# AdaLN block on eight cores: modulation folded into the projection weights, rows transposed by DMA, layer norm block by block

## Chip, cores and metric

The kernel runs on all 8 cores of one Trainium2 chip; each core computes one of the 8 batch elements (4096 rows of 1024 floats), and nothing is exchanged between cores. The metric is the device time of the slowest core, in microseconds (us).

## The reference, cut to what matters

```python
h = _layernorm(x, axis=-1) * (1 + ca) + sa          # sa, ca: one row of 1024 per batch element
z = h @ in_proj_w                                    # 1024 -> 2080 columns
z = causal depthwise conv of 4 taps over the rows of z (zeros before row 0) + conv_b
x_val = z[..., :1024];  x_gate = silu(z[..., 1024:2048]);  s_raw = z[..., -32:]
p_w = exp(clip(score_scale * s_raw, -20, 20)) * time_weight
re, im = cumsum(p_w * poly(x_val) * (cos, sin)(x_val * theta)) / cumsum(p_w), normalized
x = x + ga * ((re @ W_re + im @ W_im) * x_gate @ out_proj_w)
h = _layernorm(x, axis=-1) * (1 + cb) + sb
x = x + gb * ffn(h)                                  # two quantized linear layers with a gelu between
```

## The kernel before, in words

**Setup** computes the modulation rows (16 loads `wmh` of `wmod`, each with 12 matmul passes into `psR`), loads the projection weights as bf16 (`win_bf`, eight slices of 128 rows by 2080 columns, by GpSimd's queue), multiplies `out_proj_w` by ga (`wout_bf`, through two staging buffers `wo_st`), clamps two rows and writes them to DRAM. The last memsets of VectorE raise `pre_v`, on which every engine waits before stage A.

**Stage A** is the attention half. A core's rows are cut into 8 tiles of 512 rows (`t`), and a tile's work into 8 rounds (`oc` = 0 to 7, four heads each); `g = 8t + oc`. Every engine runs one hand-written list over `g` from -3 to 68, and pieces of different `g` are in flight together. "Round 3" below is the stretch in which VectorE runs the scan of `oc` = 3. In one round:
- TensorE: `ap_w(g-1)` (`psYa`, and `psQ` from the squares `sq`), `ap_gc(g+2)` (the gate's convolution as four fp32 matmuls into `psZg`), `ap_rp`, `ap_z(g+3)` and `ap_zg(g+3)` (the projection, eight matmuls each).
- ScalarE: `aa_sincos(g+1)`, `aa_gate(g+2)` (waits for `ap_gc`), `aa_phi(g+2)` (four `phi` and `pol`), `aa_z(g+3)` (copies of `psZv`, `psZg`), `aa_sq(g)` (waits for the scan; `ap_w(g)` waits for it).
- VectorE: `av_r`, `av_conv(g+2)`, `av_scan(g)` (two products, the scan `So`, a sum), `av_poly(g+2)` (waits for `pol`), `av_yg(g-1)`.
- GpSimd: `ag_halo(g+3)` and `ag_carry(g)`, copies of a few columns.
- SyncE: `a_diag(g+3)`, the 256 KB matrix `dg` for `ap_gc(g+3)`.

The previous tile's output is mixed in: `av_sarg` in round 0, `ap_sr`/`av_u` in rounds 1 and 2, the output projection `ap_o` with `av_res` in rounds 3 and 4. `ap_sr` and `ap_o` write the two banks `psX`.

The next tile's input is made in this order: SyncE loads four row blocks of 128 rows (`x_sb`, round 0). ScalarE takes sum and sum of squares of each block, 2.5 us a block, two blocks in round 2 and two in round 3 (`aa_stat`). VectorE computes mean and rstd of the four blocks together and writes four normalized blocks `xn_bf` in round 4 (`av_ln`). In round 5 TensorE transposes them (32 transposes, `ap_t`) into `psX`, and ScalarE moves them in eight steps to `h_bf`, times `1 + ca` plus `sa` (`aa_hf`). Then TensorE projects the 32 score columns into `psZv` (`ap_zs`), ScalarE copies them (`aa_zs`), and only then `ap_z` may write `psZv`. `av_pw`, `aa_pw` and `av_den` work on these columns in round 6, ahead of the scan.

**Then** the feed-forward weights are quantized (here called stage W) and **stage B** runs the feed-forward half over 32 row blocks. Stage B moves its quantized rows with transposing transfers (`q1f<-q1h`, 128x1024 of two bytes, and `q2f<-q2h`, 128x4096).

## Time and profile before

| | us |
|---|---|
| median of 3 runs (lowest, highest) | 2760.88 (2676.41, 2818.34) |
| the profiled execution, its own time | 2673.61 |
| its span on the slowest core, core 4 (all cores 2660.5 to 2671.6) | 2671.6 |
| setup and first tile's input, to the first scan | 227.5 |
| stage A from the first scan to the last | 1278 |
| stage B from about 1790 | 882 |

Busy over the span: TensorE 78%, VectorE 73%, ScalarE 54%, GpSimd 19%. The span is counted from the first instruction of the core to its last; the stage times are read from the timeline. In a timeline row the first number is the start, the second the length, and brackets hold the idle time of that engine before it and what ended it. "SPq" is SyncE's queue issuing a transfer. The granted clock is TensorE's: 1.0 is 2.4 GHz and 0.5 is 1.2 GHz.

### The profile page before, as it was taken

Reading aid. Unit: us, or ns where it says so; the run is one execution under the profiler, and the core shown is the slowest. Engines: PE = TensorE matmul, PEld = TensorE weight load, DVE = VectorE, ACT = ScalarE, POOL = GpSimd, SP = SyncE. Lnnn points to the kernel's source line nnn. Section 1 sums busy time; section 2 is a strip of 40 time slices with the busy share of each in tenths; the row PEclk is TensorE's granted clock in tenths of the full one; section 3 lists DMA queues with packets and bytes.
Section 4 is the critical chain, followed back from the end, with each engine's and each line's share of the span. In section 5 each row is a group of like instructions: output and inputs, shape, how many; then the busy total and the mean of one; then the engine's idle time right before and its main releaser. Section 6 shows DMA issues by size and latency. Waiting matters only on the chain.

```text
span 2671.6 us, 30329 instructions; the slowest of 8 cores (2660.5 to 2671.6 us)
## 1 busy us (share of the span) xinstructions
PE 2076.5 (78%) x8344; PEld 904.4 (34%) x8490; DVE 1962.4 (73%) x2152; ACT 1435.5 (54%) x1614; POOL 517.1 (19%) x1242
## 2 busy tenths in 40 slices
PE   5837688778787888878779620239999999999998
PEld 0213233333333333333334200014444444444443
...
GB/s 247 287 33 43 13 77 27 60 48 44 76 28 61 48 44 76 28 61 48 44 44 28 48 219 250 145 20 76 103 76 93 82 80 98 76 95 79 87 84 59
DMA packets 221236, 216.06 MB, mean 81 GB/s; under 512 B 172760, under 2 KB 172889, under 8 KB 216846
## 3 DMA queue, kind: packets, MB, share of 16 engines
...
## 4 chain that ended last, share of the span: by engine, by line
PE 53%; DVE 17%; ACT 9%; DVEq 6%; issue 6%; DMA 4%; ACTq 2%; SPq 2%; POOLq 0%; POOL 0%
PE psO L1457 17%; PE psH L1442 16%; DVE So L631 5%; PE psZg L897 4%; PE psQ L929 3%; DVE SC L619 3%; PE psX L956 3%; PE psR L283 2%; PE psZv L878 2%; DMA wst<-w1T 2%; DVEq L608 2%; ACT sq L794 2%; DVE cv L597 2%; ACT hbf L721 2%; PE psZg L889 2%
## 5 line engine op out<-in xcount | busy, mean ns | idle before, releaser
L1442 PE MATMUL psH<-w1q,q1f 128*128 128x512 bf16 x2007 | 452.1, 383 | 63.1 <-ACTq L1418 33.0
L1457 PE MATMUL psO<-w2q,q2f 128*128 128x512 bf16 x2007 | 447.4, 381 | 9.5 <-DMA q2f<-q2h 7.4
L1416 ACT ACTIVATE h_act<-psH 128x1024 bf16<-128x1024 f32 x128 | 131.1, 1024 | 534.9 <-DVEq L1338 529.8
L1442 PEld LDWEIGHTS psH<-w1q,q1f 128*128 128x128 bf16 x2048 | 201.6, 99 | 308.5 <-issue 71.3
L631 DVE TENSOR_TENSOR_SCAN So<-mask,psm 128x2063 bf16<-128x2063 bf16 x64 | 285.3, 4458 | 14.3 <-issue 14.1
L1457 PEld LDWEIGHTS psO<-w2q,q2f 128*128 128x128 bf16 x2048 | 201.2, 98 | 250.8 <-issue 11.3
L897 PE MATMUL psZg<-zg,dg 128*128 128x512 f32 x512 | 254.1, 641 | 11.3 <-POOLq L491 11.3
L487 POOL COPY zv<-halo 128x3 f32<-128x3 f32 x64 | 28.8, 451 | 1193.9 <-ACT zg L748 1193.9
L929 PE MATMUL psQ<-sq,gs_sb 128*32 128x512 bf16 x512 | 163.9, 478 | 118.1 <-ACT sq L794 117.0
L1334 DVE SCALAR_TENSOR_TENSOR psH<-psH,cB,b1B 128x1024 f32<-128x1024 f32 x128 | 165.1, 1290 | 35.9 <-PE psH L1442 27.0
L1342 DVE TENSOR_REDUCE cB<-h_act 128x1 f32<-128x1024 bf16 x128 | 156.1, 1220 | 24.4 <-issue 24.4
L775 ACT ACTIVATE phi<-cv,th_sb 128x512 int32<-128x512 f32 x256 | 163.0, 709 | 0.1
L597 DVE SCALAR_TENSOR_TENSOR cv<-zv,wcv_sb,cv 128x512 f32<-128x512 f32 x192 | 144.1, 750 | 23.2 <-POOLq L491 13.4
L619 DVE TENSOR_TENSOR SC<-SC,g_bf 128x4096 bf16<-128x4096 bf16 x64 | 146.7, 2292 | 14.9 <-issue 14.7
L897 PEld LDWEIGHTS psZg<-zg,dg 128*128 128x128 f32 x512 | 99.5, 206 | 149.5 <-issue 149.5
L1165 POOL TENSOR_SCALAR cB<-cB 128x1 f32<-128x1 f32 x192 | 138.5, 721 | 33.6 <-issue 33.6
L1419 ACT ACTIVATE junk<-h_act 128x1024 bf16<-128x1024 bf16 x128 | 135.3, 1057 | 12.8
L762 ACT ACTIVATE SC<-phi 128x2048 bf16<-128x2048 int16 x64 | 122.3, 1911 | 31.0 <-PE psYa L922 28.3
L791 ACT ACTIVATE sq<-So 128x2048 bf16<-128x2048 bf16 x64 | 122.6, 1916 | 17.9 <-DVEq L634 14.8
L878 PE MATMUL psZv<-hbf,win 128*128 128x512 bf16 x450 | 113.2, 394 | 23.6 <-ACT cs L732 15.0
L765 ACT ACTIVATE SC<-phi 128x2048 bf16<-128x2048 int16 x64 | 121.3, 1896 | 15.2 <-DVE phi L589 15.2
L919 PE MATMUL psYa<-SC,bd_sb 128*128 128x256 bf16 x512 | 76.4, 299 | 67.9 <-DVE SC L635 67.9
...
## 6 DMA issues: line engine op xcount, KB each, us to landing
...
dg<-gdiag SPq DMA_DIRECT2D x64, 256.0 KB, 2.9
xr<-x SPq DMA_DIRECT2D x64, 256.0 KB, 6.3
xmid<-xr SPq DMA_DIRECT2D x64, 256.0 KB, 2.5
...
```

The source lines that it names most:

```text
L597: e.scalar_tensor_tensor(out=two(cv_sb[b][:]), in0=dei(zv_sb[b][:, d:d + T]), scalar=wcv_sb[:, oc * 4 + d:oc * 4 + d + 1], in1=two(cv_sb[b ...
L619: e.tensor_tensor(out=sc, in0=sc, in1=g_bf[b][:].unsqueeze(1).broadcast_to([128, 8, T]), op=ALU.mult)
L631: e.tensor_tensor_scan(out=So[b][:, 0:8 * SL - 1], data0=mask[:, 1:8 * SL], data1=psm[:, 1:8 * SL], initial=0.0, op0=ALU.mult, op1=ALU.add)
L775: i = e.activation(out=phi[:, m * T:(m + 1) * T], in_=cv_sb[b][:], func=AF.Copy, scale=col(th_sb, oc * 4 + m))
L878: i = e.matmul(psZv[:], win_bf[fc][:, oc * 128:(oc + 1) * 128], h_bf[fc][:], start=(fc == 0), stop=(fc == 7))
L897: i = e.matmul(psZg[:], dg_sb[G % 2][:, d * 128:(d + 1) * 128], zg_sb[G % 2][:, d:d + T], start=(d == 0), stop=(d == 3))
L929: i = e.matmul(psQ[K:2 * K, :], gs_sb[:, oc * K:(oc + 1) * K], sq[:, k * T:(k + 1) * T], start=(oc == 0 and k == 0), stop=(oc == 7 and k = ...
L1165: e.tensor_scalar(out=col(c, tmp2), in0=col(c, dst), scalar1=col(c, dst), scalar2=col(c, tmp), op0=ALU.mult, op1=ALU.mult)
L1334: e.scalar_tensor_tensor(out=slot(u, p), in0=slot(u, p), scalar=col(cB[u % 4], 13), in1=b1B[:, p * D:(p + 1) * D], op0=ALU.mult, op1=ALU.add)
L1342: e.reduce_max(out=col(cB[u % 4], 28 + p), in_=h_act[:, p * D:(p + 1) * D], axis=AX, apply_absolute_value=True)
L1442: i = e.matmul(ph, q1f[:, fc * 128:(fc + 1) * 128], w1q[:, fc * FF + n0:fc * FF + n0 + 512], start=(fc == 0), stop=(fc == 7))
L1457: i = e.matmul(ph, q2f[:, fc * 128:(fc + 1) * 128], w2q[:, fc * D + nn * 512:fc * D + (nn + 1) * 512], start=(fc == 0), stop=(fc == 31))
```

## The change

- `1 + ca` is multiplied into `win_bf` in setup (eight VectorE operations), and `sa` is projected once: 136 matmuls of two columns (`sa` as a high and a low bf16 part) after the twelfth `wmh` load. The result goes into the convolution's bias, and its negative into the halo that stands before row 0.
- The normalized blocks are transposed by SyncE's DMA queue (`a_turn`), straight from `xn_bf` to `h_bf`. `h_bf` exists twice, one copy per parity of the tile, so tile t+1 is written while tile t is read. `ap_t`, `aa_hf`, the identity matrix and their waits on `psX` are gone.
- Layer norm goes block by block (`u` = 4t + block). `aa_stat` takes one block in each of rounds 7, 0, 1, 2; mean and rstd are nine one-column GpSimd operations a block (`ag_ln`); VectorE normalizes one block after the scan of each of rounds 0 to 3 (`av_xn`). `x_sb` and `xn_bf` have two buffers in place of four.
- The score columns go to the free 32 partitions of `psQ`, at the end of round 4. `av_pw` moves to the end of round 5 and `av_den` to the end of round 6. The product with the decay slope moves to GpSimd (`ag_tw`, round 3), which saves one VectorE operation.

The core of the diff:

```diff
                 e.tensor_copy(out=gaB[:], in_=psB[:])
-                e.drain()
+                e.drain().then_inc(v_ga, 1)
+                e.reduce_sum(out=wsum[:],
+                             in_=wcv_sb[:].rearrange("p (c d) -> p c d", d=4), axis=AX)
+                e.wait_ge(p_zb, 1)
+                e.reduce_sum(out=nzb[:],
+                             in_=psB[:, 0:2 * NC17].rearrange("p (c r) -> p c r", r=2),
+                             axis=AX)
+                e.drain()
+                e.tensor_tensor(out=wsum[:], in0=wsum[:], in1=nzb[:], op=ALU.mult)
+                e.drain()
+                e.tensor_tensor(out=cbv_sb[:], in0=cbv_sb[:], in1=wsum[:], op=ALU.add)
+                e.tensor_scalar(out=nzb[:], in0=nzb[:], scalar1=-1.0, scalar2=None,
+                                op0=ALU.mult)
+                for fc in range(8):
+                    e.tensor_scalar(out=win_bf[fc][:], in0=win_bf[fc][:],
+                                    scalar1=col(ca1_c, fc), scalar2=None, op0=ALU.mult)
...
+                    if n == 11:
+                        e.wait_ge(v_ga, 1)
+                        e.wait_ge(d_win, 128)
+                        for oc in range(NC17):
+                            w = CHUNK[oc]
+                            for fc in range(8):
+                                mm = e.matmul(psB[0:w, 2 * oc:2 * oc + 2],
+                                              win_bf[fc][:, oc * 128:oc * 128 + w],
+                                              sa2[:, 2 * fc:2 * fc + 2],
+                                              start=(fc == 0), stop=(fc == 7))
+                        mm.then_inc(p_zb, 1)
...
-            h_bf = [sb(f"hbf{i}", (128, T), BF16, SA) for i in range(8)]
-            xn_bf = [sb(f"xnbf{s}", (128, D), BF16, SA) for s in range(4)]
...
+            def a_turn(e, u):
+                t, s = divmod(u, 4)
+                e.wait_ge(v_xn, u + 1)
+                if u:
+                    e.wait_ge(d_tp[(u - 1) % 2], 16 * ((u - 1) // 2 + 1))
+                if t >= 2:
+                    e.wait_ge(p_zg, 8 * (t - 1))
+                dst = h_bf[t % 2][:].rearrange("p (c n) -> p c n", c=8)
+                e.dma_start_transpose(out=dst[:, :, s * 128:(s + 1) * 128],
+                                      in_=xn_bf[u % 2][:]).then_inc(d_tp[u % 2], 16)
+
+            def a_row(e, u):
+                e.wait_ge(v_xn, u - 1)
+                e.dma_start(out=x_sb[u % 2][:], in_=ap["x"][u * 128:(u + 1) * 128, :]) \
+                    .then_inc(d_x[u % 2], 16)
+
...
+                    if g == -3:
+                        for u in range(4):
+                            a_turn(e, u)
+                            a_row(e, u + 2)
+                    if oc <= 3 and 0 <= t and t + 1 < NT:
+                        u = 4 * (t + 1) + oc
+                        a_turn(e, u)
+                        if u + 2 < 4 * NT:
+                            a_row(e, u + 2)
...
-                        if tn:
-                            e.wait_ge(v_xn, tn)
-                        for s in range(4):
-                            if tn == 0:
-                                break
-                            e.dma_start(out=x_sb[s][:],
-                                        in_=ap["x"][tn * T + s * 128:
-                                                    tn * T + (s + 1) * 128, :]) \
-                                .then_inc(d_x[s], 16)
...
+            def ag_ln(e, u):
+                q = lnc[:, 8 * (u % 4):8 * (u % 4) + 8]
+                s_, q_, m_, v_, r_, n_, w_ = [q[:, i:i + 1] for i in range(7)]
+                e.wait_ge(a_st, u + 1)
+                e.tensor_scalar(out=m_, in0=s_, scalar1=1.0 / D, scalar2=None,
+                                op0=ALU.mult)
+                e.drain()
+                e.tensor_scalar(out=w_, in0=m_, scalar1=m_, scalar2=-EPS,
+                                op0=ALU.mult, op1=ALU.add)
+                e.drain()
+                e.tensor_scalar(out=v_, in0=q_, scalar1=1.0 / D, scalar2=w_,
+                                op0=ALU.mult, op1=ALU.subtract)
+                e.drain()
+                e.tensor_scalar(out=r_.bitcast(I32), in0=v_.bitcast(I32),
...
+                for _ in range(2):
+                    e.tensor_scalar(out=w_, in0=r_, scalar1=r_, scalar2=n_,
+                                    op0=ALU.mult, op1=ALU.mult)
+                    e.drain()
+                    i = e.tensor_scalar(out=r_, in0=w_, scalar1=1.5, scalar2=r_,
+                                        op0=ALU.add, op1=ALU.mult)
+                    e.drain()
+                e.drain().then_inc(g_ln, 1)
...
+            def ag_tw(e, t):
+                e.wait_ge(d_tw, 16 * (t + 1))
+                e.tensor_scalar(out=logtw_t[:], in0=logtw_t[:], scalar1=smallc[0:K, 6:7],
+                                scalar2=None, op0=ALU.mult)
+                e.drain().then_inc(g_tw, 1)
...
+                    u = (g + 1) // 8 * 4 + 4 + (g + 1) % 8
+                    if g >= -1 and (g + 1) % 8 < 4 and u < 4 * NT:
+                        ag_ln(e, u)
+                    if oc == 3 and t >= 0 and t + 1 < NT:
+                        ag_tw(e, t + 1)
+
+
+            def av_xn(e, u):
+                q = lnc[:, 8 * (u % 4):8 * (u % 4) + 8]
+                e.wait_ge(g_ln, u + 1)
+                e.tensor_scalar(out=xn_bf[u % 2][:], in0=x_sb[u % 2][:],
+                                scalar1=q[:, 2:3], scalar2=q[:, 4:5],
+                                op0=ALU.subtract, op1=ALU.mult).then_inc(v_xn, 1)
...
-                e.tensor_scalar(out=cs_sb[:], in0=cs_sb[:], scalar1=-20.0, scalar2=None,
-                                op0=ALU.max)
-                e.drain()
-                e.scalar_tensor_tensor(out=cs_sb[:], in0=logtw_t[:],
-                                       scalar=smallc[0:K, 6:7], in1=cs_sb[:],
-                                       op0=ALU.mult, op1=ALU.add)
+                e.wait_ge(g_tw, t + 1)
+                e.scalar_tensor_tensor(out=cs_sb[:], in0=cs_sb[:], scalar=-20.0,
+                                       in1=logtw_t[:], op0=ALU.max, op1=ALU.add)
...
-                        av_ln(e, 0)
-                    if oc == 6 and t + 1 < NT:
-                        av_pw(e, t + 1)
+                        for u in range(4):
+                            av_xn(e, u)
...
-                    if oc == 6 and t + 1 < NT:
-                        av_den(e, t + 1)
                     if 0 <= g < NG:
                         av_scan(e, g)
+                    if oc <= 3 and 0 <= t and t + 1 < NT:
+                        av_xn(e, 4 * (t + 1) + oc)
...
-                    if oc == 4 and 0 <= t and t + 1 < NT:
-                        av_ln(e, t + 1)
...
+                    if oc == 5 and t + 1 < NT:
+                        av_pw(e, t + 1)
+                    if oc == 6 and t + 1 < NT:
+                        av_den(e, t + 1)
...
+            def aa_stat(e, u):
+                b, q = u % 2, 8 * (u % 4)
+                if u >= 2:
+                    e.wait_ge(d_tp[b], 16 * (u // 2))
+                e.wait_ge(d_x[b], 16 * (u // 2 + 1))
+                e.activation(out=xn_bf[b][:], in_=x_sb[b][:], func=AF.Copy,
+                             accum_out=lnc[:, q:q + 1])
+                e.drain()
+                e.activation(out=xn_bf[b][:], in_=x_sb[b][:], func=AF.Square,
+                             accum_out=lnc[:, q + 1:q + 2])
                 e.drain().then_inc(a_st, 1)
...
                         aa_sincos(e, g + 1)
+                    if oc == 6 and t + 1 < NT:
+                        aa_pw(e, t + 1)
                     if 0 <= g + 2 < NG:
...
                     if oc == 5 and t + 1 < NT:
-                        aa_hf(e, t + 1)
                         aa_zs(e, t + 1)
...
-                    if oc in (2, 3) and 0 <= t and t + 1 < NT:
-                        aa_stat(e, t + 1, 2 * (oc - 2))
-                        aa_stat(e, t + 1, 2 * (oc - 2) + 1)
-                    if oc == 6 and t + 1 < NT:
+                    u = (g + 1) // 8 * 4 + 4 + (g + 1) % 8
+                    if g >= -1 and (g + 1) % 8 < 4 and u < 4 * NT:
+                        aa_stat(e, u)
+                    if oc == 7 and t + 1 < NT:
                         aa_dd(e, t + 1)
...
             def ap_zs(e, t):
-                e.wait_ge(a_hf, 4 * (t + 1))
+                for b in range(2):
+                    e.wait_ge(d_tp[b], 32 * (t + 1))
                 if t:
-                    e.wait_ge(a_zv, 8 * t)
+                    e.wait_ge(a_zs, t)
                 for fc in range(8):
-                    i = e.matmul(psZv[0:K, :], win_bf[fc][:, 2048:2080], h_bf[fc][:],
+                    i = e.matmul(psQ[0:K, :], win_bf[fc][:, 2048:2080], hcol(t, fc),
...
-                elif t + 1 < NT:
-                    e.wait_ge(a_hf, 4 * (t + 2))
-                else:
-                    e.wait_ge(a_hf, 4 * NT)
-                    if t:
-                        e.wait_ge(v_res, 8 * t)
+                elif t:
+                    e.wait_ge(v_res, 8 * t)
...
-                    if oc == 5 and t + 1 < NT:
-                        ap_t(e, t + 1)
-                        ap_zs(e, t + 1)
+                    if g == -3:
+                        ap_zs(e, 0)
...
+                    if oc == 4 and 0 <= t and t + 1 < NT:
+                        ap_zs(e, t + 1)
...
-            xs = x_sb
+            xs = x_sb + [sb(f"xs{i}", (128, D), F32, SB) for i in range(2, 4)]
```

ScalarE in round 2 of a tile, before (`xnbf,lnc<-x_sb` is a sum or a sum of squares of one block):

```order
L742 ACTIVATE cv<-psZv,cbv_sb,wcv_sb 128x512
L748 COPY zg<-psZg 128x512
L709 ACTIVATE xnbf,lnc<-x_sb 128x1024
L712 ACTIVATE xnbf,lnc<-x_sb 128x1024
L709 ACTIVATE xnbf,lnc<-x_sb 128x1024
L712 ACTIVATE xnbf,lnc<-x_sb 128x1024
L791 ACTIVATE sq<-So 128x8x256
L794 ACTIVATE sq<-SC 128x8x256
```

and after the change; one block is left here, and one stands in each of rounds 7, 0 and 1, which had none:

```order
L807 COPY zg<-psZg 128x512
L777 ACTIVATE xnbf,lnc<-x_sb 128x1024
L780 ACTIVATE xnbf,lnc<-x_sb 128x1024
L850 ACTIVATE sq<-So 128x8x256
L853 ACTIVATE sq<-SC 128x8x256
```

Two blocks (four operations) less stand ahead of `sq` in round 3 and one less in round 2; one more stands in each of rounds 7, 0 and 1.

VectorE in round 4, before: the last four of the thirteen small operations on `lnc`, the four normalizations, and the rest of the round:

```order
L525 SCALAR_TENSOR_TENSOR lnc<-lnc 128x4
L521 TENSOR_TENSOR lnc<-lnc 128x4
L523 TENSOR_TENSOR lnc<-lnc 128x4
L525 SCALAR_TENSOR_TENSOR lnc<-lnc 128x4
L544 TENSOR_SCALAR xnbf<-x_sb,lnc 128x1024 x4
L607 TENSOR_TENSOR pol<-cv,pol 128x512
L610 SCALAR_TENSOR_TENSOR g_bf<-pol,w,psRp 128x512
L643 TENSOR_TENSOR gate<-psYa,gate 128x512
L664 TENSOR_TENSOR xr<-xr,psX 128x512 x2
```

and after, the same round:

```order
L701 TENSOR_TENSOR SC<-SC,So 128x8x256
L730 TENSOR_TENSOR xr<-xr,psX 128x512 x2
L673 TENSOR_TENSOR pol<-cv,pol 128x512
L676 SCALAR_TENSOR_TENSOR g_bf<-pol,w,psRp 128x512
L709 TENSOR_TENSOR gate<-psYa,gate 128x512
L730 TENSOR_TENSOR xr<-xr,psX 128x512 x2
L655 TENSOR_SCALAR phi<-phi 128x2048
```

The thirteen small operations and the four normalizations have left this round.

TensorE from the end of round 4 into round 5, before (`psX<-identb,xnbf` are the transposes):

```order
L897 MATMUL psZg<-zg,dg 128x512 x4
L907 MATMUL psRp<-pwdd,sel_sb 128x512
L857 MATMUL psX<-identb,xnbf 128x128 x32
L867 MATMUL psZv<-hbf,win 32x512 x8
L878 MATMUL psZv<-hbf,win 128x512 x8
L889 MATMUL psZg<-hbf,win 128x512 x8
L919 MATMUL psYa<-SC,bd_sb 128x256 x8
L922 MATMUL psYa<-So,bd_sb 128x256 x8
```

and after, from the output projection of round 4:

```order
L927 MATMUL psZg<-hbf,win 128x512 x8
L990 MATMUL psX<-wout,gate 128x512 x16
L909 MATMUL psQ<-hbf,win 32x512 x8
L957 MATMUL psYa<-SC,bd_sb 128x256 x8
L960 MATMUL psYa<-So,bd_sb 128x256 x8
L967 MATMUL psQ<-sq,gs_sb 32x512 x8
L935 MATMUL psZg<-zg,dg 128x512 x4
L945 MATMUL psRp<-pwdd,sel_sb 128x512
L918 MATMUL psZv<-hbf,win 128x512 x8
```

The transposes are gone; the score columns (`psQ<-hbf,win`) stand one round earlier, and no ScalarE step lies between them and the projection.

## Rows read from the trace of the kernel before

**Rows 1.** One tile of stage A by the windows view: busy time (instructions) of each engine
```profile
665.00:833.00 168.00, 133.39 (x513) 58.61 (x522) 138.58 (x134) 127.38 (x138) 13.19 (x48) 0.90 0.16 51
```

**Rows 2.** VectorE timeline, the scans: start us, us, engine line op out<-in
```profile
687.96 4.46 DVE L631 TENSOR_TENSOR_SCAN So<-mask,psm 128x2063 bf16<-128x2063 bf16 x1 [0.21 <-issue]
...
736.18 4.46 DVE L631 TENSOR_TENSOR_SCAN So<-mask,psm 128x2063 bf16<-128x2063 bf16 x1 [0.21 <-issue]
...
754.48 4.46 DVE L631 TENSOR_TENSOR_SCAN So<-mask,psm 128x2063 bf16<-128x2063 bf16 x1 [0.21 <-issue]
...
772.66 4.46 DVE L631 TENSOR_TENSOR_SCAN So<-mask,psm 128x2063 bf16<-128x2063 bf16 x1 [0.21 <-issue]
...
798.01 4.46 DVE L631 TENSOR_TENSOR_SCAN So<-mask,psm 128x2063 bf16<-128x2063 bf16 x1 [0.21 <-issue]
...
827.26 4.46 DVE L631 TENSOR_TENSOR_SCAN So<-mask,psm 128x2063 bf16<-128x2063 bf16 x1 [0.21 <-issue]
...
854.03 4.46 DVE L631 TENSOR_TENSOR_SCAN So<-mask,psm 128x2063 bf16<-128x2063 bf16 x1 [0.21 <-issue]
```

**Rows 3.** VectorE timeline, between those scans; in brackets idle time before, and releaser
```profile
670.26 2.37 DVE L553 SCALAR_TENSOR_TENSOR cs<-zs,wcv_sb,cs 32x512 f32<-32x512 f32 x3 [2.38 <-ACT cs L732]
...
782.87 0.69 DVE L664 TENSOR_TENSOR xr<-xr,psX 128x512 f32<-128x512 f32 x1 [4.41 <-PE psX L956]
...
810.10 0.16 DVE L532 TENSOR_SCALAR lnc<-lnc 128x4 f32<-128x4 f32 x1
...
813.09 2.98 DVE L544 TENSOR_SCALAR xnbf<-x_sb,lnc 128x1024 bf16<-128x1024 f32 x4
```

**Rows 4.** ScalarE timeline, rounds 2 and 5
```profile
761.03 1.06 ACT L709 ACTIVATE xnbf<-x_sb 128x1024 bf16<-128x1024 f32 x1
...
766.19 1.91 ACT L791 ACTIVATE sq<-So 128x2048 bf16<-128x2048 bf16 x1 [0.21 <-issue]
...
827.03 5.47 ACT L721 ACTIVATE hbf<-psX,sa_c,ca_c 128x512 bf16<-128x512 bf16 x8
```

**Rows 5.** TensorE timeline, rounds 7 and 3
```profile
697.44 1.89 PE L929 MATMUL psQ<-sq,gs_sb 128*32 128x512 bf16 x8 [1.49 <-ACT sq L794]
...
770.04 3.57 PE L929 MATMUL psQ<-sq,gs_sb 128*32 128x512 bf16 x8 [5.19 <-ACT sq L794]
773.55 4.57 PE L897 MATMUL psZg<-zg,dg 128*128 128x512 f32 x8
```

**Rows 6.** Windows view of two such stretches; third number from the end: granted clock
```profile
697.40:699.30 1.90, 1.86 (x9) 0.75 (x9) 1.75 (x3) 1.90 (x2) 0.00 (x0) 1.00 0.03 9
770.10:773.50 3.40, 3.40 (x8) 0.92 (x8) 3.04 (x3) 3.40 (x2) 0.00 (x0) 0.50 0.00 0
```

**Rows 7.** The transposing transfers of q1f on SyncE: ns of one issue, min/median/max
```profile
L1251 SPq DMA_TRANSPOSE q1f<-q1h x32: 1232/1238/1350, 1718.5 to 2608.2; - x32
```

**Rows 8.** DMA view: out<-in, queue, count, KB each, median us to landing
```profile
dg<-gdiag SPq DMA_DIRECT2D x64, 256.0 KB, 2.9
...
q1f<-q1h SPq DMA_TRANSPOSE x32, 3.0
```

**Rows 9.** GpSimd, the tile cB: one 128x1 operation, ns min/median/max
```profile
L1165 POOL TENSOR_SCALAR cB<-cB x192: 343/345/1718, 1711.7 to 2637.6; 128x1 f32<-128x1 f32 x192
```

**Rows 10.** Setup, TensorE timeline; last row the transposes of round 5
```profile
88.05 5.88 PE L278 MATMUL psB<-ones_r,mrow 1*128 1x1 f32 x32
...
108.94 31.06 PE L283 MATMUL psR<-wmh,siluc 128*1 128x512 f32 x72
...
655.21 1.07 PE L857 MATMUL psX<-identb,xnbf 128*128 128x128 bf16 x16
```

**Rows 11.** Setup, VectorE timeline, row of the clamp
```profile
144.16 0.68 DVE L198 TENSOR_SCALAR rsgn<-mrow 1x1024 f32<-1x1024 f32 x1 [4.87 <-ACT rabs L194]
```

**Rows 12.** Transfers into wo_st, issue to landing
```profile
DMA to landing us min/median/max: 3.9/7.5/59.8
```

**Rows 13.** VectorE, a bf16 scaling of 128x2048 by its line: ns min/median/max
```profile
L1111 DVE TENSOR_SCALAR w1q<-w1q,smallc x16: 743/744/745, 1636.9 to 1703.9; 128x2048 bf16<-128x2048 bf16 x16
```

151 lines of the change are left out of this document (49 added, 102 removed).

## Prediction

> **What bounds the kernel now.** First the windows view of one tile of stage A [rows 1]: in 168.0 us VectorE is busy for 138.6, TensorE for 133.4, ScalarE for 127.4. No engine is full; the reader should see three engines of nearly equal load that wait for each other in turn. So I did not go by shares, but took the start of each scan on VectorE as a clock for the rounds [rows 2]. Rounds 6, 7 and 0 take 736.18 - 687.96 = 48.2 us together, round 1 18.3, round 2 18.2, round 3 25.35, round 4 29.25, round 5 26.8: 166.1 us for this tile, 2 less than the 168.0 that I take for a mean one, since others carry small extra waits.
>
> Then the rows between the scans, for what makes rounds 3 to 5 long. In round 3 VectorE stands idle for 4.41 us before the residual addition at 782.87 [rows 3]. It waits for TensorE, and TensorE started its `psQ` matmuls 5.19 us late, on ScalarE's `sq` [rows 5]. ScalarE's `sq` of round 2 starts at 766.19 and not at 761.03, because the sums of two blocks stand ahead of it: 5.16 us, 2.58 a block [rows 4]. The wait costs twice: the eight `psQ` matmuls take 3.57 us behind it and 1.89 behind a wait of 1.49 [rows 5], at a granted clock of 0.50 (the level of 1.2 GHz) against 1.00 (2.4 GHz) [rows 6]. Round 4 starts just as late, and has the layer norm besides: the small operations run from 810.10 to 813.09, the normalization another 2.98, so 6.0 us [rows 3]. In round 5 ScalarE spends 5.47 us on `hbf` [rows 4], and VectorE waits 2.38 us for the score columns [rows 3] and then for their exponential.
>
> **The change, part by part.** I walked the rounds once more with these durations, in the new order, each piece starting at its last wait. "Ahead" and "behind" are against the place it has now.
>
> Round 4 gains most. Before `sq` of round 3 no block is summed any more (5.2 us), and `psQ` follows the output projection at the high clock (1.7 us). VectorE then finds the projection ready. The layer norm's 6.0 us are off its list, and four idle microseconds before the additions go too. Left is its own work, a plain round and four additions of 0.7: 19.1 us, **10.1 saved**.
>
> Round 5: transposes and `hbf` are gone, and the score columns are projected at the end of round 4, so `av_pw` finds them. It still costs its work, about 4 us here, less one operation of 0.5. TensorE enters the round about 1.8 us behind, which is inside the slack that `pol` has. 20.1 us, **6.7 saved**. The cover of the transposes is time: a block is normalized by round 3 and read at the end of round 4, at least one round of 19 us later.
>
> Round 3: `sq` of round 2 comes 2.6 us sooner; the normalization adds 0.75 (2.98/4) to VectorE. But TensorE comes in behind from rounds 1 and 2 (next). 24.1 us, **1.2 saved**.
>
> Rounds 6, 7 and 0 lose. `av_den` (about 2) moves here from round 5. Rounds 7 and 0 get one block of sums each, 2.58 us on ScalarE between the copy of `zg` and `sq`. That is on a circle: `sq`, `psQ`, gate convolution, gate, `phi`, `zg`, `sq`, which takes about 15.3 us in a plain round against VectorE's 15.8. So only half a microsecond of the 2.58 is free, and TensorE's longer idle time puts `psQ` at the low clock, 1.7 more. The lag is passed on to round 1 (about 4.6 us at the gate) since `pol` has slack. These three rounds: 51.4, **3.2 lost**.
>
> Rounds 1 and 2: with TensorE 4.6 us late, `ap_sr` and so `av_u` are late, and VectorE waits about 2.3 in each; the normalization adds 0.75. 21.3 and 21.1, **5.9 lost**.
>
> Sum for a tile: -10.1 - 6.7 - 1.2 + 3.2 + 5.9 = -8.9, so 157.2 for the tile of [rows 2]. Its bounds: if the sums of rounds 7 to 2 hide wholly and TensorE keeps its clock, VectorE's own work is left, and I get 151.6, -14.5; if each of the four costs its 2.58 and the low clock's 1.7 in full and a further microsecond of the low clock in the gate convolution (4.57 behind the long wait [rows 5]), -4. Tiles 1 to 6 have all this, tile 0 the same without the previous tile's output (-11), tile 7 none. Together 6 x -8.9 - 11 = **-64**, from -35 to -102.
>
> Transfers. SyncE's queue now holds, after the scan of each of rounds 0 to 3, a transpose, a row block and then `dg`. The same transpose of 128x1024 two-byte elements is in stage B: 1.24 us of issue [rows 7], 3.0 to landing [rows 8]; `dg` alone lands in 2.9 [rows 8]. With the normalization done 6.6 us after a scan's start, 1.24 for the transpose, about 1 for the other issues and 4.5 for `dg` behind half a megabyte, `dg` is there 13.3 us after the scan's start. In the walk the gate convolution wants it at 17.4 in round 0, later in the others. So I cost the queue at nothing; 4 us of cover are in round 0, and beyond that each microsecond costs one. The destination's rows are strided here and were not there, so up to twice the time is possible, still covered.
>
> The Trainium skill would price this otherwise. Its page "VectorE: DVE Perf Modes", section "The three transpose paths", gives 1309 ns for a 128x128 transpose by DMA and 390 for one on TensorE, and its rules prefer TensorE where PSUM will do. Eight such blocks would be 10.5 us a transfer, against the 3.0 of [rows 8]. By the page `dg` would be about 3 us late in round 0 of each tile, which would take some 20 us off the gain.
>
> GpSimd: nine one-column operations a block, 0.35 each when undisturbed and at most 1.7 [rows 9], with their gaps 4 to 15 us. They stand between `ag_carry(g)` and `ag_halo(g+4)`, where GpSimd has over 13 us, and their reader comes a round later. Nothing.
>
> Setup. The 72 matmul passes that start at 108.94 are six loads' worth, 5.18 each [rows 10], so the twelfth is done at 119.3. Then 136 matmuls whose 128x128 weights are loaded for two columns each. The nearest rows are the transposes with the same weights, 1.07 us for 16, and the single-column matmuls, 5.88 for 32 [rows 10]: 9 to 25 us. I take 0.10 each, near the first, 13.6, so 133. Then on VectorE about 1 us of small sums and 8 x 0.76 for `win_bf`, by a scaling of nearly this size [rows 13]: 140. Only now does it start on `wout_bf`: two products at once, 2.4, and three rounds through the two buffers, each a transfer (3.9 at best [rows 12]), a product of 1.2 and about 1 of issue: 160.5. The clamp, at 144.16 now with 4.87 of slack [rows 11], starts at 160.5, and `pre_v` with it: **16** later, 12 to 28 with the bounds (7.5 for a transfer). The first tile's blocks then go through two buffers, with a GpSimd step and a transfer each: **+4**, 2 to 6. Stage W, stage B and tile 7 keep their lists.
>
> **Sum.** 2673.6 - 64 + 20 = 2629.6. The walk has no extra waits and the trace has 2 a tile, so I round to less gain: **2632**, -1.6%. This is against the profiled execution's own 2673.6. The three runs shown before have a median of 2760.9, 87 above it; a median after that is drawn in the same way would be higher too.
>
> **Rivals.**
> (a) The clock holds and the sums hide. For it: ScalarE has 40 us a tile without work [rows 1]. Against it: the low clock behind waits of that length [rows 5, 6]. 2673.6 - 102 + 20 = 2592.
> (b) Spreading the sums costs as much as their removal gives. For it: the circle of 15.3 us leaves no room in four rounds where it was hit in two. 2673.6 - 35 + 28 = 2667, no difference.
> (c) Slower: the transposing transfer with a strided destination holds the queue, and `dg` is late in rounds 0 to 3. With a transfer of D us in place of 3.0, the gate convolution is late by D - 3 - 4 in round 0 and about D - 3 - 8 in the other three. It decides from D about 12, where the 6.6 us a tile of net gain are gone. At D = 15 it is 8 + 3 x 4 = 20 a tile: 2632 + 140 = 2772. Against it: 32 transfers of 3.0 us [rows 8].
> (d) A transfer takes 9 to 11 us, three times that of [rows 8], since its destination is cut into short rows: `dg` is then 2 to 4 us late in round 0 and in time in the others, 3.3 x 6 = 20 us. 2652. The page named above has the price that would lead here.
>
> **Chances.** The walk 0.46 (2605 to 2655), (a) 0.21, (b) 0.16, (c) 0.10, (d) 0.07. About 2% (53 us) is what a measurement of this kernel can tell from no change. Below 2620 lie (a) and two fifths of the walk: faster 0.40. Slower (above 2727) is (c), 0.10. The rest, 0.50, within 2%. The range reaches from (a) to (b) and somewhat above, 2580 to 2705; it leaves out (c) and the far ends.
>
> **What would show it.** Scans a tile apart at 157 to 159 us and not 168; round 4 near 19 and round 5 near 20, rounds 1 and 2 longer than now, at 21. VectorE without an idle time on `zs`. `psQ` at 3.5 us in rounds 7, 0, 1 and 2. Transposes of `xnbf` at 1.2 us of issue and 3 to landing, and no wait of TensorE for `dg`. In setup, 136 matmuls in 9 to 25 us, and the first scan about 20 us later, at 247. The prediction is wrong if TensorE waits for `dg`, if `psQ` keeps 1.9 us in rounds 7 to 2, or if the first scan is later than 265.

## The result, and the profile after

| | before | after |
|---|---|---|
| median of runs, us (lowest, highest) | 2718.64 (2674.86, 2818.34), 4 runs | 2600.45 (2599.21, 2601.53), 4 runs |
| ratio, without the executions named below | | 0.9721 (0.9707 to 0.9735): faster by 2.8% |
| the profiled execution; its slowest core's span | 2673.61; 2671.6 (core 4) | 2601.53; 2600.0 (core 2) |

In some executions of this program, of any version, the cores of a die get a lower clock and the time is up to 11% longer; the times below are medians of the others (of `pe_turn`, `turn_x5` and `turn_x5_dg_first` there is only one each), 2676 to 2681 for the kernel before.

One tile as in [rows 1], here tile 3 from its first scan to the next tile's, by the windows view (columns: busy us and instructions of TensorE, its weight loads, VectorE, ScalarE, GpSimd; granted clock, DMA share, GB/s):

```profile
693.30:846.70 153.40, 129.33 (x489) 55.67 (x488) 136.06 (x118) 121.73 (x130) 52.42 (x85) 0.92 0.24 63
```

VectorE is now busy for 136.1 of 153.4 us, 89%, where [rows 1] has 82%. Its work is hardly less; what went is waiting. GpSimd has gone from 13 us to 52. The clock of the rounds, as in [rows 2] (VectorE timeline of after, the scans of rounds 0 to 7 and the next 0):

```profile
693.36 4.46 DVE L697 TENSOR_TENSOR_SCAN So<-mask,psm 128x2063 bf16<-128x2063 bf16 x1 [0.21 <-issue]
710.72 4.46 DVE L697 TENSOR_TENSOR_SCAN So<-mask,psm 128x2063 bf16<-128x2063 bf16 x1 [0.21 <-issue]
729.84 4.46 DVE L697 TENSOR_TENSOR_SCAN So<-mask,psm 128x2063 bf16<-128x2063 bf16 x1 [0.21 <-issue]
750.87 4.46 DVE L697 TENSOR_TENSOR_SCAN So<-mask,psm 128x2063 bf16<-128x2063 bf16 x1 [0.21 <-issue]
774.09 4.46 DVE L697 TENSOR_TENSOR_SCAN So<-mask,psm 128x2063 bf16<-128x2063 bf16 x1 [0.21 <-issue]
792.86 4.46 DVE L697 TENSOR_TENSOR_SCAN So<-mask,psm 128x2063 bf16<-128x2063 bf16 x1 [0.21 <-issue]
812.72 4.46 DVE L697 TENSOR_TENSOR_SCAN So<-mask,psm 128x2063 bf16<-128x2063 bf16 x1 [0.21 <-issue]
830.89 4.46 DVE L697 TENSOR_TENSOR_SCAN So<-mask,psm 128x2063 bf16<-128x2063 bf16 x1 [0.21 <-issue]
846.71 4.46 DVE L697 TENSOR_TENSOR_SCAN So<-mask,psm 128x2063 bf16<-128x2063 bf16 x1 [0.21 <-issue]
```

Differences of such starts, us, in tile 3, for before, the walk of the prediction, after, and the experiments below (times on each run's slowest core; [rows 2] takes rounds 6 and 7 from the tile ahead, with tile 3's own they are 48.6 and the tile 166.4):

| round | 6+7+0 | 1 | 2 | 3 | 4 | 5 | tile |
|---|---|---|---|---|---|---|---|
| before [rows 2] | 48.2 | 18.3 | 18.2 | 25.4 | 29.3 | 26.8 | 166.1 |
| predicted | 51.4 | 21.3 | 21.1 | 24.1 | 19.1 | 20.1 | 157.2 |
| after | 51.4 | 19.1 | 21.0 | 23.2 | 18.8 | 19.9 | 153.4 |
| `pe_turn` | 53.4 | 21.8 | 21.2 | 23.5 | 18.8 | 25.2 | 164.0 |
| `fill_pe_turn` | 51.4 | 20.3 | 21.0 | 23.2 | 18.8 | 25.2 | 159.9 |
| `before_spread` | 51.1 | 22.2 | 20.9 | 23.9 | 24.1 | 28.4 | 170.5 |
| `ln_on_vector` | 53.7 | 21.8 | 21.3 | 21.6 | 19.1 | 19.9 | 157.4 |
| `stat_behind_sq` | 52.7 | 19.5 | 20.2 | 19.7 | 19.0 | 19.9 | 150.9 |
| `cand2` | 51.3 | 19.0 | 19.3 | 18.9 | 18.5 | 19.9 | 146.9 |

Means over the eight cores, in both traces, for the whole: first scan 8.7 us later, tile 0 shorter by 10.5, tiles 1 to 6 by 69.6 together, tile 7 by 0.2, from the last scan to the end 1.0 longer: 70.5 less.

TensorE in rounds 5, 6 and 7 of that tile and in the next round 0, as in [rows 5] (a row is put down here to the round whose scan runs last before it; [rows 5] counts by TensorE's list, one round further on; timeline, `psQ` and the `psYa` ahead of it), and the windows view of three of these stretches, as in [rows 6] (third number from the end: granted clock):

```profile
798.91 1.03 PE L957 MATMUL psYa<-SC,bd_sb 128*128 128x256 bf16 x8 [0.59 <-DVE SC L701]
...
804.40 3.36 PE L967 MATMUL psQ<-sq,gs_sb 128*32 128x512 bf16 x8 [3.56 <-ACT sq L853]
...
818.78 1.87 PE L957 MATMUL psYa<-SC,bd_sb 128*128 128x256 bf16 x8 [2.57 <-DVE SC L701]
...
822.45 1.89 PE L967 MATMUL psQ<-sq,gs_sb 128*32 128x512 bf16 x8 [0.34 <-ACT sq L853]
...
840.76 2.58 PE L967 MATMUL psQ<-sq,gs_sb 128*32 128x512 bf16 x8 [0.25 <-ACT sq L853]
...
859.27 3.55 PE L967 MATMUL psQ<-sq,gs_sb 128*32 128x512 bf16 x8 [4.58 <-ACT sq L853]
```

```profile
818.80:820.40 1.60, 1.60 (x8) 1.15 (x9) 1.20 (x3) 1.60 (x2) 0.96 (x6) 0.50 0.05 10
822.50:824.30 1.80, 1.80 (x9) 0.66 (x9) 1.48 (x2) 1.80 (x1) 0.00 (x0) 1.00 0.00 0
859.30:862.70 3.40, 3.40 (x8) 0.98 (x8) 3.02 (x3) 3.30 (x4) 3.04 (x3) 0.50 0.24 84
```

In round 6 the idle time falls ahead of `psYa` and not ahead of `psQ`. The low clock is then paid in `psYa`, 1.87 in place of 1.03 us, while ScalarE is still at `sq`, and `psQ` finds the high clock. The same holds in part for round 7. In round 0 it falls ahead of `psQ`, on the circle, and `psQ` takes 1.7 longer.

The first of the products `ap_sr` and VectorE's first `gate` with them, in round 1 (TensorE and VectorE timelines of after, then TensorE of before; the scans start at 710.72 and 736.18):

```profile
715.77 1.98 PE L980 MATMUL psX<-srdd,sel_sb 32*128 32x512 f32 x4
...
717.27 1.29 DVE L724 TENSOR_TENSOR gate<-psX,gate 128x512 bf16<-128x512 f32 x2
...
737.02 1.98 PE L946 MATMUL psX<-srdd,sel_sb 32*128 32x512 f32 x4
```

TensorE is 5.0 us behind the scan where it was 0.8, and VectorE still does not wait.

The transposes (issue in ns, min/median/max), the transfers' landing as in [rows 8], and the small operations of `ag_ln` on GpSimd, as in [rows 9]:

```profile
L497 SPq DMA_TRANSPOSE hbf<-xnbf x32: 1232/1236/2034, 174.3 to 1221.5; - x32
```

```profile
dg<-gdiag SPq DMA_DIRECT2D x64, 256.0 KB, 3.6
...
hbf<-xnbf SPq DMA_TRANSPOSE x32, 3.1
```

```profile
L580 POOL TENSOR_SCALAR lnc<-lnc x64: 335/2236/4519, 171.4 to 1214.4; 128x1 f32<-128x1 f32 x64
```

One of them, begun during a product of VectorE (GpSimd and VectorE timelines): it ends 0.2 us after the product does.

```profile
726.24 2.24 POOL L580 TENSOR_SCALAR lnc<-lnc 128x1 f32<-128x1 f32 x1 [0.17 <-issue]
...
725.97 2.29 DVE L685 TENSOR_TENSOR SC<-SC,g_bf 128x4096 bf16<-128x4096 bf16 x1 [0.24 <-issue]
```

Setup, TensorE and VectorE, as in [rows 10, 11]:

```profile
111.13 10.46 PE L310 MATMUL psR<-wmh,siluc 128*1 128x512 f32 x24
121.53 3.63 PE L328 MATMUL psB<-sa,win 128*128 128x2 bf16 x136
125.02 22.46 PE L310 MATMUL psR<-wmh,siluc 128*1 128x512 f32 x48
```

```profile
125.27 0.20 DVE L270 TENSOR_REDUCE nzb<-psB 128x17 f32<-128x34 f32 x1 [12.38 <-PE psB L328]
...
125.97 5.45 DVE L280 TENSOR_SCALAR win<-win,ca_c 128x2080 bf16<-128x2080 bf16 x8
...
152.83 0.68 DVE L202 TENSOR_SCALAR rsgn<-mrow 1x1024 f32<-1x1024 f32 x1
```

The 136 matmuls take 3.6 us in all, 0.027 each. VectorE begins the clamp at 152.8, right behind `wout_bf` and without slack, 8.7 later than in [rows 11].

### The profile page after: what moved, and what is told of

It is laid out like the page before. It is cut to its first block, busy times and chain, and to the rows that moved or that the text cites. A ratio compares the mean times of both kernels' runs of the same rounds, so it can differ in the third digit from the quotient of the medians.

```text
span 2600.0 us, 30707 instructions; the slowest of 8 cores (2592.3 to 2600.0 us)
## 1 busy us (share of the span) xinstructions
PE 2058.8 (79%) x8370; PEld 883.4 (34%) x8370; DVE 1953.7 (75%) x2060; ACT 1389.7 (53%) x1550; POOL 804.1 (31%) x1538
## 4 chain that ended last, share of the span: by engine, by line
PE 58%; DVE 16%; DVEq 7%; DMA 6%; issue 5%; ACT 4%; ACTq 2%; SPq 1%; POOLq 1%; POOL 0%
PE psO L1492 17%; PE psH L1477 17%; PE psZg L935 5%; DVE So L697 5%; PE psX L990 4%; PE psQ L967 4%; DVE SC L685 2%; DMA wst<-w1T 2%; PE psX L980 2%; PE psZv L918 2%; DVE cv L663 2%; PE psZg L927 2%; DVEq L667 2%; DVEq L1148 2%; DMA wmh<-wmod 1%
## 5 line engine op out<-in xcount | busy, mean ns | idle before, releaser
L967 PE MATMUL psQ<-sq,gs_sb 128*32 128x512 bf16 x512 | 174.7, 503 | 125.7 <-ACT sq L853 125.7
L935 PE MATMUL psZg<-zg,dg 128*128 128x512 f32 x512 | 247.8, 628 | 9.9 <-POOLq L549 9.7
L545 POOL COPY zv<-halo 128x3 f32<-128x3 f32 x64 | 20.4, 319 | 716.3 <-ACT zg L807 715.9
L580 POOL TENSOR_SCALAR lnc<-lnc 128x1 f32<-128x1 f32 x64 | 141.9, 2218 | 11.7 <-issue 11.7
L821 ACT ACTIVATE SC<-phi 128x2048 bf16<-128x2048 int16 x64 | 122.3, 1911 | 36.8 <-PE psYa L960 33.6
L850 ACT ACTIVATE sq<-So 128x2048 bf16<-128x2048 bf16 x64 | 122.4, 1913 | 18.3 <-DVEq L700 13.5
L967 PEld LDWEIGHTS psQ<-sq,gs_sb 128*32 128x32 bf16 x512 | 55.5, 117 | 221.4 <-issue 200.4
```

Source lines behind the costliest of these rows:

```text
L580: e.tensor_scalar(out=w_, in0=r_, scalar1=r_, scalar2=n_, op0=ALU.mult, op1=ALU.mult)
L935: i = e.matmul(psZg[:], dg_sb[G % 2][:, d * 128:(d + 1) * 128], zg_sb[G % 2][:, d:d + T], start=(d == 0), stop=(d == 3))
L967: i = e.matmul(psQ[K:2 * K, :], gs_sb[:, oc * K:(oc + 1) * K], sq[:, k * T:(k + 1) * T], start=(oc == 0 and k == 0), stop=(oc == 7 and k = ...
```

## Experiments

**The transposes back on TensorE.** `pe_turn`, the core of its edit against the changed kernel:

```diff
-                        a_turn(e, u)
+                    if oc == 5 and t + 1 < NT:
+                        ap_t(e, t + 1)
+                        ap_zs(e, t + 1)
...
+                        i = e.activation(out=h_bf[0][:, k * T:(k + 1) * T],
+                                         in_=psXb[c % 2][:, j * T:(j + 1) * T],
+                                         func=AF.Identity)
```

> The changed kernel with one part undone: the transposes are again 32 TensorE operations of round 5 into psX, and ScalarE copies them to a single h_bf in eight steps, a plain copy since 1 + ca stays folded. Layer norm stays block by block, with four xn_bf buffers. The walk: round 5 gets back 5.5 us of ScalarE copies and the wait for the score columns, about 5 us a tile in seven tiles, so 2600 + 35 = 2635 (2625 to 2650), and only round 5 longer in the distances of the scans. If the transposing transfer were the main gain of the change, it is above 2655. If ScalarE's idle time hides the copies, it is below 2610.

2673.3 us: 73 more than the changed kernel (67 by the means over the cores) and level with the kernel before, where 35 were expected. The edit also puts the score columns back from the end of round 4 into round 5, behind `aa_hf`, and `av_pw` waits for them there. Round 5 got its 5.3, as expected, but rounds 6 to 1 got as much again. TensorE in rounds 5, 6, 7 and 0 of `pe_turn`:

```profile
847.80 1.89 PE L986 MATMUL psQ<-sq,gs_sb 128*32 128x512 bf16 x8 [2.72 <-ACT sq L855]
...
859.39 1.03 PE L976 MATMUL psYa<-SC,bd_sb 128*128 128x256 bf16 x8 [0.83 <-DVE SC L693]
...
864.39 3.41 PE L986 MATMUL psQ<-sq,gs_sb 128*32 128x512 bf16 x8 [3.08 <-ACT sq L855]
...
884.23 3.26 PE L986 MATMUL psQ<-sq,gs_sb 128*32 128x512 bf16 x8 [4.68 <-ACT sq L855]
...
903.69 3.57 PE L986 MATMUL psQ<-sq,gs_sb 128*32 128x512 bf16 x8 [5.89 <-ACT sq L855]
```

TensorE enters round 6 later, so the wait ahead of `psYa` has shrunk (0.83 against 2.57) and the wait ahead of `psQ` is there in its place. The `psQ` of rounds 6, 7 and 0 are slow, on the circle. The one of round 5 is not, behind a wait of 2.72, so a wait alone does not decide the clock.

**Is it the clock?** `fill_pe_turn` is `pe_turn` with useless matmuls in that wait; `fill_after` is the changed kernel with them in rounds 5 and 0 alone.

```diff
                 i.then_inc(p_wm, 1)
+                if oc in (5, 6, 7, 0) and G >= 8:
+                    e.wait_ge(v_res, 8 * (G // 8 - (1 if oc == 0 else 0)))
+                    for k in range(16 if oc == 0 else 12):
+                        e.matmul(psX[0][:], bd_sb[:, 0:128], bd_sb[:, 0:512],
+                                 start=True, stop=True)
                 e.wait_ge(a_sq, G + 1)
```

> pe_turn cost 10 us a tile and not the 5 of round 5: rounds 0 and 1 were 2 to 3 us longer too, and psQ took 3.3 to 3.6 us at 1.2 GHz in rounds 6, 7 and 0, behind waits of 3.1 to 5.9 us for sq. Here TensorE has work without use in those waits: 12 matmuls of 128x512 into psX (16 in round 0), between psYa and psQ of rounds 5, 6, 7 and 0, 2.7 us and 3.5 us. Theory, that the low clock on the circle of sq, psQ and the gate makes that second half: psQ is 1.9 us there and rounds 0 and 1 fall to 17.4 and 19.2, 5 us a tile, so 32 us under pe_turn: 2640 (2630 to 2650). Rival, that the lag comes from the transposes' place in round 5 itself: 2665 or more.

> The changed kernel with the same useless matmuls in rounds 5 and 0 alone, where psQ waits for sq. If the low clock costs what the prediction gave it: psQ of round 0 is 1.9 us in place of 3.55, and the long rounds 0 and 1 of tiles 1 and 6 (18.9 and 22.1) are gone: 6 x 1.6 + 8 = 18, so 2582 (2575 to 2592). Rounds 1 and 2 keep the low clock, psX is in use there. If VectorE's list hides it: 2600.

`fill_pe_turn`: 2648.1, 25 under `pe_turn`, in rounds 6, 0 and 1; 32 were expected. TensorE timeline of `fill_pe_turn`, rounds 7 and 0:

```profile
867.18 2.75 PE L985 MATMUL psX<-bd_sb 128*128 128x512 bf16 x12
869.87 1.90 PE L991 MATMUL psQ<-sq,gs_sb 128*32 128x512 bf16 x8
...
881.65 3.62 PE L985 MATMUL psX<-bd_sb 128*128 128x512 bf16 x16
887.70 3.52 PE L991 MATMUL psQ<-sq,gs_sb 128*32 128x512 bf16 x8 [2.43 <-ACT sq L855]
```

More work, less time: the low clock makes about a third of `pe_turn`'s 73 us. Where a wait was left behind the filling, as in round 0 here, the clock fell all the same. `fill_after`: 2595.8, some 5 less than the changed kernel, not 18. By the means over the cores tiles 0 to 6 are 11 us shorter and the first scan is 3 later, though nothing in setup differs; so a few microseconds of setup are no more than its own variation. `psQ` of round 0 is at 1.89 there, but round 0 is as long as before; the smaller lag shows in rounds 1 and 2, which are 0.8 to 0.9 shorter in the mean over cores and tiles 1 to 6, and round 3 is the same. The kernel after has little left to gain by the clock in round 0.

**Layer norm's small operations back on VectorE.**

```diff
             def av_xn(e, u):
-                e.wait_ge(g_ln, u + 1)
+                ag_ln(e, u)
```

> The changed kernel with mean and rstd of each block on VectorE, ahead of the normalization, in place of GpSimd. Before, these small operations took 3.0 us for four blocks at once, and one column alone takes about as long, so VectorE gets 12 us a tile more. The walk, in which VectorE's list sets rounds 0 to 3 nearly everywhere: 8 to 11 us a tile, 2600 + 65 = 2665 (2645 to 2685). If VectorE's waits for TensorE in rounds 1 to 3 take it in: 2600 to 2620.

2616.8, 16 more. A block's nine operations take 2.4 us on VectorE, 9.6 a tile, 67 in seven. By the means over the cores the tiles grow by 18 of these, and the first scan comes 6 earlier, so nearly three quarters were hidden. In tile 3 rounds 0 and 1 grow by 2.4 and 2.7, and round 3 shrinks, since VectorE waited for TensorE there. The mechanism of the rival held more than mine.

**The sums spread, without the rest of the change.**

```diff
-                    if oc in (2, 3) and 0 <= t and t + 1 < NT:
-                        aa_stat(e, t + 1, 2 * (oc - 2))
-                        aa_stat(e, t + 1, 2 * (oc - 2) + 1)
+                    u = (g + 1) % 8
+                    if g >= -1 and u < 4 and (g + 1) // 8 + 1 < NT:
+                        aa_stat(e, (g + 1) // 8 + 1, u)
```

> The kernel before with one part of the change alone: a block's sums stand in each of rounds 7, 0, 1 and 2, ahead of sq, in place of two blocks in round 2 and two in round 3; the row blocks are loaded two rounds earlier for that. Layer norm, transposes and all else as before. The walk: rounds 3 and 4 gain 3 and 4.5 us, rounds 7 to 2 lose about 3, so 4 to 5 us a tile, 2673 - 30 = 2643 (2633 to 2655). Rival of the prediction that spreading costs as much as it gives: 2673 within 8.

The row blocks are loaded two rounds earlier for it; TensorE never waits for `dg` here. 2684.6 against 2677.0 for the kernel before beside it, ratio 1.0018 (0.9973 to 1.0064): no difference that the whole times can tell. Rounds 3 and 4 gain 1.5 and 5.2 us in tile 3; rounds 6 to 0 lose 2.4, round 1 3.9, round 2 2.7, round 5 1.6. By the means over the cores tiles 1 to 6 are 13 us longer and tile 0 is 3 shorter. Alone, the spreading gives back all that it gains and somewhat more: the prediction's rival (b) holds for this part, and the 30 us expected of it did not come.

**The sums behind sq.**

```diff
-                    if g >= -1 and (g + 1) % 8 < 4 and u < 4 * NT:
-                        aa_stat(e, u)
                     if oc == 7 and t + 1 < NT:
                         aa_dd(e, t + 1)
                     if 0 <= g < NG:
                         aa_sq(e, g)
+                    if g >= -1 and (g + 1) % 8 < 4 and u < 4 * NT:
+                        aa_stat(e, u)
```

> The changed kernel with one thing moved: ScalarE sums a block behind the squares sq of the round, not ahead of them. Theory of the prediction, that the sums cost by holding up sq, and TensorE's psQ falls to 1.2 GHz behind the wait: psQ is back at 1.9 us in rounds 0 to 2, and rounds 0 to 3 lose 2 to 3 us a tile in all, 2600 - 18 = 2582 (2572 to 2592). Rival, that the circle through ScalarE is full, so the sums cost the same behind sq, as they now hold up the sine of the next round: 2600 within 5, or up to 15 slower.

2587.0, 13 less, within the theory's range. Round 3 falls from 23.2 to 19.7. `psQ` is at 1.9 to 2.7 us in rounds 1 and 2 of tiles 1 to 6, but still at 3.0 to 3.6 in round 0, where 1.9 was expected. Round 0 is longer, since VectorE now waits for GpSimd ahead of the normalization (VectorE timeline of `stat_behind_sq`, round 0):

```profile
848.49 1.23 DVE L701 TENSOR_TENSOR SC<-SC,So 128x2048 bf16<-128x2048 bf16 x1
852.17 0.81 DVE L616 TENSOR_SCALAR xnbf<-x_sb,lnc 128x1024 bf16<-128x1024 f32 x1 [2.46 <-POOLq L586]
```

**How much cover the queue has.** Extra transposes ahead of each, into a spare buffer:

```diff
+                for r in range(2):
+                    e.dma_start_transpose(out=junkt[:].rearrange("p (c n) -> p c n", c=8),
+                                          in_=xn_bf[u % 2][:]).then_inc(d_tp[u % 2], 16)
+                    e.wait_ge(d_tp[u % 2], 48 * (u // 2) + 16 * (r + 1))
```

> The changed kernel with each transposing transfer preceded by two more of the same size from the same block into a spare buffer, each waited for, so that SyncE's queue is held for about 9.3 us a block in place of 3.1. The prediction's formula for the queue: dg is late by 9.3 - 3 - 4 = 2.3 us in round 0 of six tiles and in time in rounds 1 to 3, 14 us; the four blocks of the first tile come up to 6.2 us later each, 20. So 2600 + 34 = 2634 (2620 to 2650). Rival, that the queue has much less cover than the 4 and 8 us of the walk: over 2670.

The same with `range(4)` is `turn_x5`; `turn_x5_dg_first` has `a_diag(e, g + 3)` ahead of the `a_turn` calls in `a_sync` besides.

> As turn_x3, with four more transfers ahead of each, about 15.5 us a block. The prediction's formula: 8.5 us in round 0 and 4.5 in each of rounds 1 to 3, 22 us a tile in six tiles, 132; first tile 45. 2600 + 177 = 2777 (2740 to 2810), and TensorE waits for dg. Rival, that a slow transpose costs only by the score columns at the end of round 4, which have more than a round of cover: 2645.

> turn_x5 with one thing moved: in SyncE's list dg of a round is issued ahead of the transposes, not behind them. If the cost of a slow transpose is dg standing behind it in the queue, TensorE's wait for dg is gone and 90 to 130 us of turn_x5's loss with it; left are the first tile, 45, and row blocks that are loaded behind the transposes, up to 4 us a round: 2600 + 45 + (0 to 90), so 2645 to 2735. If the loss is the transfers themselves, it stays at turn_x5's time.

2673.2, 2793.5 and 2645.9. The first scan comes 18 and 44 us later in the first two, as expected. But tiles 0 to 6 of `turn_x3` cost 48 us more by the means over the cores (58 on the slowest), where the formula gave 14, and its rival, less cover, has the better number. `turn_x5` lies in its range. SyncE in round 0 of `turn_x3`, and TensorE's gate convolution behind it, just after the scan of round 1:

```profile
912.73 1.23 SPq L502 DMA_TRANSPOSE hbf<-xnbf  x1
914.05 0.53 SPq L507 DMA_DIRECT2D x_sb<-x  x1
914.67 0.39 SPq L529 DMA_DIRECT2D logtw<-iotaD  x1
915.16 0.79 SPq L486 DMA_DIRECT2D dg<-gdiag  x1
```

```profile
919.87 6.41 PE L940 MATMUL psZg<-zg,dg 128*128 128x512 f32 x8 [4.55 <-DMA dg<-gdiag]
```

The wait is 4.6 us and not 2.3, and behind it the gate convolution takes 6.4 in place of 3.7, at a granted clock of 0.56. TensorE waits for `dg` 15 times on this core, 44.6 us in all, and not in round 0 alone. With `dg` first in the list it never does, and the tiles of `turn_x5` are back within 4 us of those after, though each transposing step still takes five times as long. So the price of a slow transfer is what stands behind it in the queue, and not the transfer.

**Put together.** `cand1` and `cand2` (which also normalizes at the end of VectorE's round, the last piece of the diff; `wo(fc)` is one product for `wout_bf`, `st` the old condition for the sums):

```diff
+                    if 2 <= g + 3 < NG:
+                        a_diag(e, g + 3)
                     if g == -3:
                         for u in range(4):
                             a_turn(e, u)
...
+                for fc in range(3):
+                    wo(fc)
                 e.wait_ge(p_zb, 1)
...
+                    if fc % 2 and fc > 1:
+                        wo(fc // 2 + 2)
...
+                    if st and u % 4 == 0:
+                        aa_stat(e, u)
...
                         aa_sq(e, g)
+                    if st and u % 4:
+                        aa_stat(e, u)
...
                         av_yg(e, g - 1)
+                    if oc <= 3 and 0 <= t and t + 1 < NT:
+                        av_xn(e, 4 * (t + 1) + oc)
```

> cand2 without its third part: VectorE normalizes a block right behind the scan again. The question is how much of cand2's gain is the wait of VectorE for GpSimd's layer norm, 0.35 to 2.5 us a block in stat_behind_sq. If that wait is the larger part of what stat_behind_sq left: 2 to 3 us a tile more than cand2, 2551 + 16 = 2567 (2560 to 2575). If it was hidden: within 5 us of cand2, and then the sums' place and the dg order made the gain.

> The changed kernel with four things moved and no operation added: (1) dg ahead of the transpose in SyncE's list; (2) the sums of blocks 1 to 3 of a tile behind sq, block 0 stays ahead; (3) VectorE normalizes a block at the end of its round's list, where GpSimd's layer norm has come; (4) in setup wout_bf's first three products are done while VectorE waits for the 136 matmuls, the others between the scalings of win_bf. Setup is 9 us shorter (pre_v at 156.5 as before the change), rounds 1 to 3 go to VectorE's own list, 19, 19 and 19.5 us, so 148 a tile against 155: 2600 - 9 - 42 = 2549 (2540 to 2572). If rounds 1 to 3 are bound by the circle through ScalarE, only (4) counts with the 14 us of stat_behind_sq: 2577.

> cand2 with the useless matmuls in rounds 5, 6, 7 and 0. Tiles 2 and 5 of cand2 take 150.5 and 151.3 us, the others 147 to 148, and in tile 5 psQ is at 3.6 us in rounds 7 and 0. If that is the low clock: all tiles 147, 8 us less, 2542 (2535 to 2550). If VectorE's list is the bound in all tiles but these, no tile is under 146.5. Against it: work put ahead of psQ where sq is not late delays psQ by up to 2.7 us, then 2555 to 2570.

`cand1` 2581.3, ratio 0.9644 (0.9614 to 0.9674); `cand2` **2552.3**, ratio to before 0.9525 (0.9465 to 0.9585), 48 us under the changed kernel and the best of all. The late normalization is worth 29 us (23 by the means over the cores), where 16 was expected. VectorE's waits for GpSimd's layer norm behind the first scan are 22.1 us, 20 times, in `cand1`, and 0.5 in `cand2`; the 23 to 25 us ahead of the first scan are in both. Setup gave nothing clear of its 9: the first scan is at 234.7 and 236.5 by the means over the cores, against 236.8, with the same setup in both. The clamp is no longer behind `wout_bf`, but VectorE waits 8.5 to 8.9 us for its rows, which TensorE's passes behind the 136 matmuls make: it starts 4.2 after the last of them in both, at 146.9 and 150.1. In the changed kernel these passes end at 147.5, so the rows were there about 1 us ahead of the clamp at 152.8, and no more than that was to be had (an estimate from these starts). So `cand2` met its total (2549) partly by luck: the tiles gave 48 for 42, setup nothing for 9. No run has the order of `dg` or the setup part alone. `fill_cand2` was 2559.8, 7 slower: where `sq` is hardly late, filling stands in the way.

## Why the prediction was right or wrong

It said 2632 with a range of 2580 to 2705, and 2600 came. The range held; 2632 itself lay within 2% of before and the measured 2.8% does not, a case that had stood at 0.40.

The steps below erred by 16 us in the tiles and 11 in setup, both the same way, so the time fell just below the walk's own range (2605 to 2655). It lies nearer to rival (a)'s 2592, and that is luck: (a) had the clock hold and the sums hide, and in rounds 0 to 2 `psQ` is at the low clock. Its bound of -102 is also an error of sum; 6 x -14.5 - 11 is -98.

- **Rounds 4, 5, 3, 2 and 6 to 0** came out as walked: 18.8, 19.9, 23.2, 21.0 and 51.4 against 19.1, 20.1, 24.1, 21.1 and 51.4. VectorE no longer waits for `zs`. `av_pw` and `av_den` cost what they were given.
- **Round 1: missed, 19.1 for 21.3**, in four tiles of six. The step that failed is the 2.3 us that VectorE was to wait for `ap_sr` there. In tiles 2 to 5 it does not wait. TensorE's lag, put at 4.6, is there at 4.2 in tile 3 (5.0 us behind the scan for 0.8), but VectorE comes to these products only 6.5 us after the scan, so that much lag was free. In tiles 1 and 6 `ap_sr` starts 8.0 and 7.5 us after the scan, VectorE waits 2.2 and 1.4, and round 1 is at 22.1 and 21.6, as predicted. Missed too is "puts `psQ` at the low clock" in round 7: `psQ` is at 2.6 there, because the idle time falls ahead of `psYa`, and at 3.6 only ahead of the long tile 6. The claim of 3.5 us held for rounds 0, 1 and 2 (3.55, 3.34, 3.23), not for round 7, and round 5 has a slow one (3.36) that was not foreseen, hidden behind VectorE.
- **The tile.** In the mean it went from 166.7 to 155.1, 11.6 and not 8.9; 69.6 in six tiles for 53.4. By the means over cores and tiles round 1 (20.1 for 21.3) is 7 of the 16 us between, round 3 (23.5 for 24.1) 4, and 3.5 are that the tile of [rows 2], 166.1, was shorter than the mean. Tile 0: 10.5 for 11. Tile 7, stage W and stage B: nothing, as said.
- **Setup and first tile: missed by size, 8.7 for 20.** The term is the 136 matmuls: 13.6, with bounds of 9 and 25, against a measured 3.6. The bounds were drawn from transposes and from one-column fp32 matmuls, 0.07 and 0.18 each; two bf16 columns take 0.027, less than either. The scalings (5.45 for 6) and the rounds through `wo_st` behind them (21.5 from 131.3 for 20.5 from 140) were right. The chain of the first tile cost about 1 more, for 4. (These are rows of the slowest cores; the 8.7 is the mean of eight.)
- **The queue** cost nothing, as said, and for a thinner reason. The transposes were priced rightly (1.24 and 3.0; measured 1.24 and 3.1), and `dg` came about 14 us after the scan in round 0 (issued at 9.1 to 10.3, landed at 13.5 to 14.3 in tiles 2 to 4). But it is wanted at 15.8 to 16.1 and not 17.4: 2 us of cover in place of 4. "Beyond that each microsecond costs one" was too little as well: in `turn_x3` 44.6 us of waits for `dg` go with 58 us on the same core. Rivals (c) and (d) were priced too low: (c)'s condition "from D about 12" would be 9.3, where all the gain was gone, the longer first tile included, and (d), 20 us for a D of 9 to 11, would be 48. Neither happened, since D is 3.1.
- **The page's price.** The Trainium skill ("VectorE: DVE Perf Modes", section "Rules for kernel authors") advises TensorE for a 128x128 transpose where a PSUM destination will do, and the DMA otherwise. This case does not bear that out: eight blocks take 3.1 us by DMA beside other work, not the 10.5 estimated from the page, and putting them back on TensorE, with ScalarE's copies and later score columns, cost 73 us.
- **GpSimd** was put at nothing and cost little: behind the first scan VectorE waits for it 16 times, mostly 0.35 us and 7.4 in all. Its operations took up to 4.5 us and not 1.7.
- **Which part gives the gain.** Undone one at a time, the transposes are worth 73 us and GpSimd's layer norm 16; the spreading alone loses 8, setup 9. That is 72 together, but by the means over the cores it is 67 + 10 - 9 - 9 = 60 of 70.5: the parts lean on each other, and some 10 us are put down to none. The gain of the spread sums in rounds 3 and 4 and their loss in the other rounds cancel, and the expectation for `before_spread` was wrong by that. Round 4 fell by 10.8 in the mean: `before_spread` has 5.4 of it, and `pe_turn` keeps it all, so it is not the transposes. That the other 5.3 are the layer norm's 6.0 off VectorE's list is argued, not shown by a run. Nor does a run undo the folding of `1 + ca` alone.
